# Two sums banks with the row turn between their halves, and the heads' statistics split over VectorE, GpSimd and ScalarE

### Which function is being tuned?

```python
x = x + tanh(g_xattn[0]) * mlstm_cell(layernorm(x), ctx, ctx)
#   h = (C / (max(|C.sum|, exp(-m)) + EPS)) @ v ; h as a row of 256
#   mu = h.mean(-1); var = h.var(-1); (h - mu) / sqrt(var + LN_EPS) * ln_scale
x = x + tanh(g_ffn[0]) * moe(layernorm(x), wg, w1, b1, w2, b2)
#   logits = xt @ wg; top-2 of softmax; tokens sorted into E x cap slots;
#   gelu(disp @ w1 + b1) @ w2 + b2, weighted, summed back
```

### What was edited?

The sums go to banks 6 and 7 in turn. The turned row and the router move to bank 1 behind the early exponents (columns 256 and up), so the turn now waits for this step's `decays`; it stands between two halves of `head_sums`. The heads' mean comes from the accumulator of `head_scale`, times -1/256 on GpSimd; the sum of squares is a new ScalarE activation at the end of its step; one GpSimd `pow` on two columns serves the heads of one batch and the rows of another. The copy of `iota_rep` goes from GpSimd to VectorE; VectorE waits for GpSimd's second index copy before `rest_w(0, 0)`; the parts' loads and stores are reordered on the SyncE queue; `turn_max(1)` and `keep_max(1)` go from step 2 to step 1.

```diff
         def sums_bank(b):
-            return 6 if b < B - 1 else 0
-        def turn_bank(b):
-            return 7 if b < B - GB else b - (B - GB) + 1
+            return 6 + b % 2
+        def turn_place(b):
+            return (1, 2 * S) if b < B - GB else (2 + b - (B - GB), 0)
...
-            def head_rstd(b):
...
+            def powers(n):
+                k = n % 2
+                if n == 0:
+                    pool.wait_ge(pw_c, 1)
+                if live(n - 1, B):
+                    pool.wait_ge(hsq_done, n)
+                if live(n - 3, B):
+                    pool.wait_ge(sq_done, n - 2)
+                nc.gpsimd.tensor_scalar(pw_sum[:, k], pw_in[:, k], 1.0 / D, LN_EPS, ALU.mult, ALU.add).then_inc(pw_added, 1)
+                pool.wait_ge(pw_added, n + 1)
+                nc.gpsimd.tensor_tensor(pw[:, k], pw_sum[:, k], neg_half[:, 0:PV], ALU.pow).then_inc(pw_done, 1)
+            def head_mean(b):
+                pool.wait_ge(hn_done, b + 1)
+                nc.gpsimd.tensor_scalar(h_nm[:, b % 2], h_sum[:, b % 2], -1.0 / D, None, ALU.mult).then_inc(hnm_done, 1)
...
+            def head_squares(b):
+                act.wait_ge(hnm_done, b + 1)
+                if b >= 1:
+                    act.wait_ge(hsq_done, b)
+                nc.scalar.activation(x_sq[:, 1], hn[:, b % 2].rearrange("p h e -> p (h e)"), ACT.Square, bias=h_nm[:, b % 2],
+                                     accum_out=pw_in[:, (b + 1) % 2, 0:1]).then_inc(hsq_done, 1)
...
                 if live(b - ROUTE_LAG, B):
                     copy_xnT(b - ROUTE_LAG)
+                if live(b - SQ_LAG, B):
+                    squares(b - SQ_LAG)
...
                 if live(b - NORM_LAG, B):
                     norm_rows(b - NORM_LAG)
+                if live(b - HEAD_LAG, B):
+                    head_squares(b - HEAD_LAG)
...
-            def head_sums(b):
+            def head_sums(b, second):
-                if 1 <= b < B - 1:
-                    pe.wait_ge(hn_done, b)
-                for j in range(NJ):
+                if b >= 2:
+                    pe.wait_ge(hn_done, b - 1)
+                for j in range(NJ // 2 * second, NJ // 2 * (second + 1)):
...
             def turn_xn(b):
-                if 1 <= b < B - GB:
-                    pe.wait_ge(xnT_done, b)
+                if b < B - GB:
+                    pe.wait_ge(exp_done, b + ROUTE_LAG + 1 if b + ROUTE_LAG < B else B)
...
                 if live(b, B):
                     exponents(b)
                     scores(b)
+                if live(b - SUMS_LAG, B):
+                    head_sums(b - SUMS_LAG, 0)
                 if live(b - ROUTE_LAG, B):
                     turn_xn(b - ROUTE_LAG)
+                if live(b - SUMS_LAG, B):
+                    head_sums(b - SUMS_LAG, 1)
...
-                nc.vector.tensor_tensor(hn[:, k], hp(b)[:, :, 0:DH], rden[:, k].unsqueeze(2).broadcast_to([P, HEADS, DH]),
-                                        ALU.mult).then_inc(hn_done, 1)
-            def head_stats(b):
-                nc.vector.bn_stats(h_st[:, b % 2], hrow[:, b % 2]).then_inc(p1_seq, 1)
-            def head_mean(b):
-                nc.vector.bn_aggr(h_mv[:, b % 2], h_st[:, b % 2]).then_inc(h_stat, 1)
+                nc.vector.scalar_tensor_tensor(out=hn[:, k], in0=hp(b)[:, :, 0:DH], scalar=1.0,
+                                               in1=rden[:, k].unsqueeze(2).broadcast_to([P, HEADS, DH]), op0=ALU.mult,
+                                               op1=ALU.mult, accum_out=h_sum[:, k]).then_inc(hn_done, 1)
...
+            dve.wait_ge(ix_done, 2)
             rest_w(0, 0)
```

More of the change, by code:

```diff
@@ L153, in flamingo_block @@
         hn = sb("hn", [P, 2, HEADS, DH], stack=cell)
[L154 to L157, removed]
+        PV = 2
+        pw_in = sb("pw_in", [P, 2, PV], stack=cell)
+        pw_sum = sb("pw_sum", [P, 2, PV], stack=cell)
+        pw = sb("pw", [P, 2, PV], stack=cell)
+        h_sum = sb("h_sum", [P, 2, 1], stack=cell)
+        h_nm = sb("h_nm", [P, 2, 1], stack=cell)
         h_sc = sb("h_sc", [P, 2, D], stack=cell)
@@ L161, in flamingo_block @@
         x_sq = sb("x_sq", [P, 2, D], stack=cell)
-        x_ss = sb("x_ss", [P, 2, 1], stack=cell)
-        x_var = sb("x_var", [P, 2, 1], stack=cell)
-        x_rstd = sb("x_rstd", [P, 2, 1], stack=cell)
         x_bias = sb("x_bias", [P, 2, 1], stack=cell)
@@ L243, in flamingo_block @@
         lhs_c = sem("lhs_c")
+        pw_c = sem("pw_c")
         rt_c = sem("rt_c")
@@ L272, in flamingo_block @@
         nmT_done = sem("nmT_done")
-        part_st = [sem("part_st0"), sem("part_st1")]
+        a_st = [sem("a_st0"), sem("a_st1")]
+        m_st = [sem("m_st0"), sem("m_st1")]
         tg_done = sem("tg_done")
@@ L285, in flamingo_block @@
         hn_done = sem("hn_done")
-        h_stat = sem("h_stat")
-        h_pool = sem("h_pool")
-        h_rs = sem("h_rs")
+        hnm_done = sem("hnm_done")
+        hsq_done = sem("hsq_done")
         hsc_done = sem("hsc_done")
@@ L292, in flamingo_block @@
         sq_done = sem("sq_done")
-        x_pool = sem("x_pool")
+        pw_added = sem("pw_added")
+        pw_done = sem("pw_done")
         x_rs = sem("x_rs")
@@ L430, in _, with store_a, store_m @@
                          zero_tile[:].unsqueeze(1).broadcast_to([P, CAP // P, D])).then_inc(dump_st, 16)
-            def store_parts(t):
+            def store_a(t):
                 sp.wait_ge(sc_v[t], A_SPLIT)
-                sp.dma_start(a_dram[t].rearrange("j r h q s -> (j r h) q s"), parts[:, 0, :, t]).then_inc(part_st[t], 16)
+                sp.dma_start(a_dram[t].rearrange("j r h q s -> (j r h) q s"), parts[:, 0, :, t]).then_inc(a_st[t], 16)
+            def store_m(t):
                 sp.wait_ge(sc_v[t], M_SPLIT)
@@ L437, in store_parts, with load_a @@
                     sp.dma_start(m_dram[:, t, late].rearrange("q j r h s -> (j r h) q s"),
-                                 parts[:, 1, :, t, late * SH:(late + 1) * SH]).then_inc(part_st[t], 16)
-            def load_z(p):
+                                 parts[:, 1, :, t, late * SH:(late + 1) * SH]).then_inc(m_st[t], 16)
+            def load_a(p):
                 t, j, r = split_batch(2 * p)
-                k = p % 2
-                slots = slice(2 * k, 2 * k + 2)
+                slots = slice(2 * (p % 2), 2 * (p % 2) + 2)
                 if p >= 2:
@@ L447, in load_z, with load_m @@
                 sp.dma_start(z_lhs[PARTS:PARTS + KA, slots, 0:S],
-                             a_dram[t, j:j + 2, r].rearrange("j h q s -> (h q) j s")).then_inc(z_ld[k], 16)
+                             a_dram[t, j:j + 2, r].rearrange("j h q s -> (h q) j s")).then_inc(z_ld[p % 2], 16)
+                for c in range(DC):
+                    sp.dma_start(z_lhs[DC * PARTS:DC * PARTS + NJ * PARTS, slots, S + c * SH:S + (c + 1) * SH],
+                                 a_dram[t, j:j + 2, r, c * NJ:(c + 1) * NJ, :, 0:SH]
+                                 .rearrange("j h q s -> (h q) j s")).then_inc(z_ld[p % 2], 16)
+            def load_m(p):
+                t, j, r = split_batch(2 * p)
+                slots = slice(2 * (p % 2), 2 * (p % 2) + 2)
                 sp.dma_start(z_rhs[0:PARTS, slots, 0:LATE],
-                             m_dram[:, t, 1, j:j + 2, r].rearrange("q j h s -> q j (h s)")).then_inc(z_ld[k], 16)
+                             m_dram[:, t, 1, j:j + 2, r].rearrange("q j h s -> q j (h s)")).then_inc(z_ld[p % 2], 16)
                 for c in range(DC):
-                    hs = slice(c * NJ, (c + 1) * NJ)
-                    sp.dma_start(z_lhs[DC * PARTS:DC * PARTS + NJ * PARTS, slots, S + c * SH:S + (c + 1) * SH],
-                                 a_dram[t, j:j + 2, r, hs, :, 0:SH].rearrange("j h q s -> (h q) j s")).then_inc(z_ld[k], 16)
                     sp.dma_start(z_rhs[c * PARTS:(c + 1) * PARTS, slots, LATE:CW],
-                                 m_dram[:, t, 0, j:j + 2, r, hs].rearrange("q j h s -> q j (h s)")).then_inc(z_ld[k], 16)
+                                 m_dram[:, t, 0, j:j + 2, r, c * NJ:(c + 1) * NJ]
+                                 .rearrange("q j h s -> q j (h s)")).then_inc(z_ld[p % 2], 16)
             def load_low(p):
@@ L481, in _ @@
                 load_low(p)
-            store_parts(0)
-            sp.wait_ge(part_st[0], 16 * 3)
+            store_a(0)
+            store_m(0)
+            sp.wait_ge(a_st[0], 16)
+            load_a(0)
+            sp.wait_ge(m_st[0], 16 * 2)
+            load_m(0)
+            load_a(1)
+            load_m(1)
             STORE_LAG = 4
             for p in range(B // 2 + STORE_LAG):
-                if p < B // 2:
-                    load_z(p)
+                if p == 2:
+                    store_a(1)
+                    store_m(1)
+                if p == B // 4:
+                    sp.wait_ge(a_st[1], 16)
+                    sp.wait_ge(m_st[1], 16 * 2)
+                if 2 <= p < B // 2:
+                    load_a(p)
+                    load_m(p)
```

(118 more changed lines are left out.)

### Where does the old version spend its time?

How to read it: one execution, slowest core, us unless ns; L and a number is a source line. 1 busy time by engine, 2 the same in 40 slices (tenths; PEclk the granted TensorE clock), 3 DMA queues, 4 the chain that set the end, 5 groups by cost and what they waited for, 6 DMA issues and landing times.

```text
span 599.8 us, 15674 instructions
## 1 busy us (share of the span) xinstructions
PE 526.7 (88%) x6021; PEld 458.3 (76%) x6053; DVE 389.5 (65%) x886; ACT 281.6 (47%) x496; POOL 276.7 (46%) x418
## 2 busy tenths in 40 slices
PE   6986788888645198999999999999999999999993
PEld 5984566666414177988989989989989889899893
DVE  5944999999799457664664773853853864765610
ACT  2764477667536344534543542542542632643411
POOL 7501566666622542247255265274364453541344
PEclk7897999999985699999999999999999999999998
DMA  8911133344721125165155146146236235330333
GB/s 263 354 59 36 38 103 104 96 124 135 266 72 9 37 72 177 18 162 92 21 126 124 28 81 167 36 67 170 45 53 175 54 43 177 62 35 0 36 36 36
DMA packets 55559, 56.81 MB, mean 95 GB/s; under 512 B 12896, under 2 KB 51264, under 8 KB 55376
## 3 DMA queue, kind: packets, MB, share of 16 engines
q1 hardware_dynamic: 43216, 39.00, 20.4%
q0 software_dynamic: 12288, 17.05, 17.9%
HBM read 37.68 MB, written 18.35 MB: 93 GB/s over the span
## 4 chain that ended last, share of the span: by engine, by line
PE 77%; DVE 10%; issue 5%; POOL 3%; ACT 3%; DMA 1%; SPq 1%; ACTq 0%; DVEq 0%; POOLq 0%
PE ps L1111 10%; PE ps L1130 10%; PE ps L1128 10%; PE ps L1129 10%; PE ps L1113 10%; PE ps L1112 10%; PE ps L1012 3%; PE ps L934 3%; PE ps L1096 2%; PE ps L917 1%; PE ps L991 1%; PE ps L906 1%; POOL xg L663 1%; PE ps L1027 1%; PE ps L979 1%
## 5 line engine op out<-in xcount | busy, mean ns | idle before, releaser
L675 POOL DMA_INDIRECT out_dram<-y_w,s_ix x64 | 100.5, 1570 | 172.9 <-ACT y_w L863 161.0
L1128 PE MATMUL ps<-w2h,hh 128*128 128x256 f32 x512 | 145.5, 284 | 0.0
L1130 PE MATMUL ps<-w2h,hl 128*128 128x256 f32 x512 | 144.4, 282 | 0.0
L1129 PE MATMUL ps<-w2l,hh 128*128 128x256 f32 x512 | 144.3, 282 | 0.0
L853 ACT ACTIVATE hf<-ps,b_cols 128x512 f32<-128x512 f32 x128 | 88.0, 688 | 88.8 <-PE ps L1113 88.8
L1111 PE MATMUL ps<-xh,w1h 128*128 128x512 f32 x256 | 101.2, 395 | 2.7 <-DVE xl L1586 2.7
L1113 PE MATMUL ps<-xh,w1l 128*128 128x512 f32 x256 | 101.2, 395 | 0.0
L1112 PE MATMUL ps<-xl,w1h 128*128 128x512 f32 x256 | 101.1, 395 | 0.0
L1128 PEld LDWEIGHTS ps<-w2h,hh 128*128 128x128 f32 x512 | 96.5, 189 | 0.0
L1129 PEld LDWEIGHTS ps<-w2l,hh 128*128 128x128 f32 x512 | 96.5, 188 | 0.0
L1130 PEld LDWEIGHTS ps<-w2h,hl 128*128 128x128 f32 x512 | 96.5, 188 | 0.0
(11 more groups left out here) (195 smaller groups left out, 832.2 us busy)
## 6 DMA issues: line engine op xcount, KB each, us to landing
w_raw<-in_L_ffn_w_dram SPq DMA_DIRECT2D x16, 1024.0 KB, 6.4
x_all<-in_x_dram SPq DMA_DIRECT2D x8, 512.0 KB, 8.2
c_all<-in_ctx_dram SPq DMA_DIRECT2D x8, 512.0 KB, 8.7
xn_scratch<-xn SPq DMA_DIRECT2D x16, 256.0 KB, 2.6
out_dram<-x_all SPq DMA_DIRECT2D x8, 512.0 KB, 3.9
v_low<-in_ctx_dram SPq DMA_DIRECT2D x32, 64.0 KB, 2.6
out_dram<-zero_tile SPq DMA_DIRECT2D x1, 1024.0 KB, 10.5
b_all<-in_L_ffn_b_dram SPq DMA_DIRECT2D x1, 1024.0 KB, 8.3
```

Source lines behind the costliest of these rows:

```text
L675: nc.gpsimd.indirect_dma_start(out, bass.IndirectOffsetOnAxis(ap=s_ix[:, k, j:j + 1], axis=0), y_w[:, k, j], None, compute_op=ALU.add).the ...
L1128: nc.tensor.matmul(o, hh[:, k, m, js], w2h[:, wk, m], start=(m == 0), stop=False)
L1129: nc.tensor.matmul(o, hh[:, k, m, js], w2l[:, wk, m], start=False, stop=False)
L1130: last = nc.tensor.matmul(o, hl[:, k, m, js], w2h[:, wk, m], start=False, stop=(m == HC - 1))
```

### What were the times without the change?

| | |
|---|---|
| median of 3 runs | 600.97 us |
| profiled execution, its time | 601.58 us |
| its span | 599.8 us |
| PE busy | 526.7 us (88%) |
| DVE busy | 389.5 us (65%) |
| ACT busy | 281.6 us (47%) |
| POOL busy | 276.7 us (46%) |
| 120 to 150 us: PE, DVE, ACT, POOL busy of 30 us | 24.70, 28.04, 20.77, 19.85 us |
| 270 to 600 us: PE busy of 330 us | 320.25 us |

### What happened to the run time?

Change in run time: -0.7%.

The kernel after takes 596.47 us, the median of 8 runs (594.64 to 597.83), against 601.0 us (598.8 to 602.91) for the kernel before: a ratio of 0.993, 95% interval 0.9907 to 0.9954.

What follows compares the result with a forecast made beforehand. VectorE's list was taken to set the pace before, ScalarE's loop after. 601.0 + 3 (steps with a row to turn) - 2 (first steps) - 0.5 (drain) - 2.5 (hand-over) = 599.0 us; range 594 to 604.5 us.

Steps and rivals of the forecast that it cites:

- VectorE sets the pace before, and its list gets shorter: Batch pipeline: VectorE, busy 28 of 30 us, sets the 3.28 us step; its own loop falls to some 2.7 us.
- the first steps: Start of the batch pipeline, steps with no row to turn: a gain of about 2 us.
- ScalarE becomes the limit, and gives that back: Batch pipeline, 26 steps with a row to turn: ScalarE's loop averages 3.4 us, losing 26 x 0.12, about 3 us.
- the routing: ScalarE's loop: in two steps of four, waits for the router behind half the head sums add some 0.5 us.
- The drain: Drain of the pipeline: one pow for two shortens GpSimd's part, the new square lengthens the chain; about -0.5 us.
- The hand-over to the experts: Gathers of 2.57 and about 1.9 us fall to 0.95 without VectorE's subtractions; first rows some 2.5 us earlier.
- The expert stretch: The experts' part, on TensorE, after the hand-over: claimed not to change.

### Why was the prediction right, and where its terms were not?

The forecast was 599.0 us, 2 us faster, with 594 to 604.5 as the range; measured were 596.5 us, 4.5 us faster. The main cause of the gain is not in the batch pipeline, which most of the change rewrites. Two moves beside it make it: GpSimd's copy of `iota_rep` goes to VectorE, and VectorE holds back the first weight subtractions until GpSimd's second index copy is done. With these two put alone into the kernel before it took 597.1 us against 601.5; with the two taken out of the changed kernel it took 600.5 us, a ratio of 0.9994 with an interval of 0.9969 to 1.0018. That interval leaves up to 1.9 us to all the rest of the change together; the traces show some 1.3 us of it, from the third to the last decay. The new order of the loads and stores and the earlier `turn_max(1)` and `keep_max(1)` are in that rest and were not tried by themselves.

- **VectorE sets the pace before, and its list gets shorter: right.** Its busy time in 120 to 150 us fell from 28.04 to 22.60 us. In the first steps, which have no row to turn, the gain was 1.8 us between the third and the seventh decay, where 2 us were forecast. Whether the shorter list or the second sums bank gave it was not separated.
- **ScalarE becomes the limit, and gives that back: right in kind, wrong in size.** The forecast was that the turned row's trip through TensorE and the new square make ScalarE's list the longest. It put a step at 3.4 us and the loss at 26 x 0.12, about 3 us. Measured: a step of 3.31 us and a loss of 0.5 us over 25 steps. The terms of the loop were good (decay, trip of 0.58, copy and three squares or norms give 3.13 us in a plain step, where 3.17 was said). The mis-sized one is the routing: 0.5 us was put on each of two steps in four, but only the router's step costs that (3.69 us from decay to decay, 0.56 more than a plain step), the one with the logits only 0.2. That this loop is the limit was shown by the changed kernel with ScalarE's rows' square moved ahead of the copy and its norm ahead of the router's small copies: the step fell to about 3.1 us and the time to 592.2 us. Its chain of waits runs mostly through TensorE, so that TensorE's own list seems to be a second limit close behind.
- **The drain (one `pow` in place of two, a longer chain for the new square), -0.5 us: the right way, too small.** From the last decay to the first reduction of the logits, 11.38 us became 10.72, and 0.61 of these are the copy of `iota_rep`, which now stands in between. With the copy back on GpSimd the changed kernel needs 10.11 us, 1.3 less than before. From that reduction to the comparison `req` of the second choice, 4.01 us became 3.53: VectorE had waited 0.38 us for ScalarE's exponentials there.
- **The hand-over to the experts (gathers no longer beside VectorE's weight subtractions), -2.5 us: right, and the largest single part.** From the read of the slots to the first expert matmul, 16.00 us became 13.24. The second and third gather fell from 2.57 and 1.88 to 0.96 and 0.95 us. With VectorE's wait for the second index copy put alone into the kernel before, it took 598.5 us against 601.5. The subtractions, started later, still ended before they were needed, and the long gathers (2.38 us) are now those of a unit that has time.
- **What the sum left out: the copy of `iota_rep`.** It was in the diff and had no term. On GpSimd, for 1.89 us, it held up the VectorE operation with two operands in SBUF that came beside it: the comparison of 0.39 us took 1.78, 1.4 us too long, and in the changed kernel with the copy put back it was another, of 0.39 us, that took 2.01. On VectorE the copy takes 0.69 us. From the last decay to the end of the comparison the move gave 1.7 us in the kernel before (16.86 to 15.12, both with the held-back subtractions) and 2.2 in the changed one (16.88 to 14.64). It was to be read beforehand: a comparison on as many elements stands elsewhere in the list at 0.39 us. The Trainium skill, "SBUF — State Buffer", section "Who interferes with whom", states that a VectorE instruction with two SBUF inputs contends with a GpSimd instruction that reads SBUF, and that the ports which the two engines share are an exclusive lock. The trace agrees: the copy ended at 169.87 us and the comparison at 170.12, while a VectorE reduction, which has one input, kept its 0.39 us beside the copy. For VectorE's `tensor_tensor` that section of the Trainium skill infers that it does not stall the generation of DMA descriptors. Here gathers took 2.57 us beside one and 0.95 without, and the measurement decides; whether the descriptors or the reading of the indices were held up, no run here separates.
- **What came back elsewhere.** From the comparison to the read of the slots the changed kernel is 0.8 us slower. The last 16 slot matmuls, from 193.46 us, took 1.87 us where they took 1.05 before; the granted clock was 0.81 over 190 to 195 us and 0.50 (1.2 of 2.4 GHz) over 195 to 200. The instructions ahead of them are the same, and so is TensorE's idle time just before, 2.48 us. The expert stretch, for which no change was forecast, is 1.6 us longer in the profile; the last part comes back to it.

The nearness of the forecast is in part luck. By stretches of the two profiles, the pipeline gave 1.3 us where a loss of 1 was forecast, the part from the last decay to the comparison gave 2.5 where 0.5 was, and the hand-over 2.8 for 2.5: three errors the same way, 4.6 us together. Against them stand 2.8 us that had no term: 0.4 ahead of the third decay, 0.8 in the slot matmuls and 1.6 in the expert stretch.

### What carries over to other kernels?

Shortening the list of the busiest engine is worth only the distance to the next list: write out the other engines' loops with their idle trips (here ScalarE's new loop took 3.31 us a step, and the kernel before had taken 3.29), and look whether an independent operation can fill the trip. Look for single operations that take several times what their equals take; beside them there is often an operation of the other of VectorE and GpSimd, and moving one of the two can cost less than it gives, as here 0.6 us on VectorE's list. In a change of many parts, price each line of the diff, the one-line moves too: here two of them made the gain.

### What did the runs show of the hardware?

- A gather by indirect DMA on GpSimd takes 0.95 us in most places and 2.4 to 2.6 us when it starts while a VectorE subtraction of 128x2048 fp32 from SBUF (2.29 us) is running; the next one, which starts in the second subtraction, takes 1.9. In the kernel before the two ended 0.84 and 0.82 us after the subtraction in which they had started. So it was in all six profiles, for the gathers that lay beside the subtractions and no others.
- The granted clock differs between executions at the same place. In the window of 50 to 60 us it was 0.66 in four of the six profiles, the kernel before and the changed one among them, and 1.00 in the two kernels that put moves from behind the pipeline into the kernel before, whose third decay came at 56.0 and 55.8 us and not at 58.6. Those moves act 100 us later, so this isn't theirs, and the 0.4 us ahead of the third decay is not put down to the change either.
- Right behind the eight fp32 matmuls that stand between the slot matmuls, sixteen of these took 1.05 us in all six profiles, but the sixteen that start 3.5 us later took 1.05, 1.25, 1.30 or 1.87 us. It was 1.86 or 1.87 in the three profiles with the copy on VectorE, 1.05 to 1.30 in the three with it on GpSimd; whether the placement does it was not tried.
- The expert stretch took 385.8 us in two profiles, with a granted clock of 1.00 in 216 to 240 us, and 387.2 to 387.4 us in the other four, with 0.93 there. The kernel before and the changed one run alike up to an idle time of TensorE of 1.89 us, which ends 14.2 us after the first expert matmul in both; from 16 to 24 us after that matmul the clock was 1.00 in the one and 0.83 in the other. The short stretch stands in the kernel before and in the one with the held-back subtractions alone, so that wait does not by itself lengthen it. What decides between the two was not tried.
